# Sixteen-head local attention in two stacks: the blocks of neighbouring tiles in a new order on every engine

## The chip, the cores and the metric

The kernel runs on all 8 cores of one Trainium2 chip. No core talks to another during the run. The time of a run is that of its slowest core, in microseconds of the device.

## What is computed

A batch of 4 sequences of 512 tokens with 128 channels goes through a stack of six layers, a global attention, and the same six layers once more (each time half of the result is added to the input of the stack, behind a normalisation). One layer is a local attention of 16 heads with 64 channels and a gated network of 341 hidden channels. From the reference:

```python
        q = l2norm(q) * qs
        k = l2norm(k) * ksc
        ...
        q = q * cos * scale + rotate_half(q) * sin * scale
        inv = 1.0 / scale
        k = k * cos * inv + rotate_half(k) * sin * inv
        out = local_attention(q, k, v)
        ...
        return a * jax.nn.gelu(gate, approximate=False) @ W2 + b2
```

Local attention looks from a window of 32 tokens at itself and at the window before it, with a softmax over 64 keys. The global attention has 16 heads of 8 channels and sigmoid weights.

## The kernel before

Two cores share a sequence. In stack one a core computes all 512 tokens, which are 4 tiles of 128 to a layer, 24 tiles in all. In stack two it computes only its own 384 tokens, 3 tiles to a layer, 18 tiles. `T` counts the tiles.

`stack(k)` writes one program for each engine. It is a loop over `STEPS`, and in a step `t` the engine works on blocks of three neighbouring tiles, in an order written out by hand, one for stack one (`n == TILES[0]`) and one for stack two (`else`). Each block waits for semaphores that count tiles, so any order that doesn't close a ring of waits gives the same result. An engine runs its blocks strictly in the order written.

The blocks of one tile, in the order of the data:

- `project` and `values` (TensorE, three passes in fp16) write Q, K, V into two banks `proj`; `squares` (ScalarE) and `rotary` (VectorE) read them, `add` (GpSimd) sums up the rotary; `store_v` (ScalarE) copies V.
- The norms of Q (half 0) and K (half 1): `norm2` and `floor_norm` (VectorE), `log_norm` (ScalarE: a logarithm `lnv`, then an exponential `y0`), `inv_norm` (VectorE: `ya`, `yb`, `rn`), `normalise` (GpSimd).
- `turn_qk` (TensorE), `store_qk` (ScalarE), `carry` (GpSimd: the last window of keys), `scores` (TensorE).
- `add_mask` and `row_max` (VectorE), `subtract` (GpSimd), `exps` (ScalarE), `sums` (VectorE), `turn_prob` (TensorE), `store_prob` (ScalarE), `outputs` (TensorE), `scale_out` (VectorE), `turn_out`, `store_out`, `out_product`, `resid1`.
- The gated network: `f_centre`, `f_square`, `f_var`, `f_veps`, `f_rstd`, `f_rep`, `f_scale`, `f_affine`, `f_hidden`, `f_gelu` (ScalarE), `f_gated` (VectorE), `f_w2`, `resid2`; `next_in` (VectorE) splits the result into the fp16 pair that is the input of the same tile in the next layer.
- In stack one `split_next` also splits the weights of the next layer, on ScalarE and VectorE, in three of a layer's four tiles.

ScalarE holds one set of function tables at a time. Two calls in the step load a set by hand: `act.preload_act_table_set(TABLE_EXP)` has the logarithm and the exponential, `act.preload_act_table_set(TABLE_GELU)` has GELU. Where a function stands behind a load whose set lacks it, the build puts a load of its own in front. Copies, squares and the affine step need neither.

## Time and profile before

| | |
|---|---|
| time, median of 2 runs | 1038.54 us (1037.1 to 1039.97) |
| the profiled execution | 1038.4 us |
| its span (slowest core; the others from 1022.2) | 1036.6 us |
| VectorE busy | 825.4 us (80%) |
| TensorE busy | 800.3 us (77%) |
| ScalarE busy | 632.7 us (61%) |
| GpSimd busy | 558.7 us (54%) |
| GELU groups of stack one, first and last | 76.26 and 542.16 us |
| GELU groups of stack two, first and last | 669.69 and 1026.96 us |

The span is the time from the first to the last instruction of that core. Busy time is that of an engine's own instructions; waits are not in it. A step of a stack can be read off as the distance of two neighbouring GELU groups, since each tile has one.

### The profile page before, as it was taken

The numbers are of one execution on the slowest core, as the hardware profiler recorded it, in microseconds if no ns is written. First come the engines' busy times: TensorE is split into PE (matmuls) and PEld (weight loads), VectorE is DVE, ScalarE is ACT, GpSimd is POOL, SyncE is SP. The second block draws the span as 40 slices with busy tenths as digits, with TensorE's granted clock in tenths as the row PEclk, the third lists the DMA queues.
The fourth block names the chain that finished last, engine by engine and source line by source line (L and its number), as shares of the span: only waits on it lengthen the run. The fifth ranks groups of instructions, "written<-read, shape, count | busy, mean of one in ns | idle before, by whom it ended". The sixth has DMA issues, their size and how long they took to land. (4 is left out here: it accounts for less than half of the span.)

```text
span 1036.6 us, 36466 instructions; the slowest of 8 cores (1022.2 to 1036.6 us)
## 1 busy us (share of the span) xinstructions
PE 800.3 (77%) x14858; PEld 586.7 (57%) x14858; DVE 825.4 (80%) x1634; ACT 632.7 (61%) x1275; POOL 558.7 (54%) x560
## 2 busy tenths in 40 slices
PE   3588778878787698889865956877788787878875
PEld 1266556656665476667752223655666565656664
DVE  3999999899899879998735237878889889878852
ACT  2467677767676567756743734665566665666654
POOL 2676576656666556656413006655565556555540
PEclk9999999999999989989997976999999999999997
DMA  8724333432513533322104101132412324121220
GB/s 248 194 61 130 99 103 77 131 100 57 175 43 94 155 84 84 104 58 69 43 1 157 49 1 41 44 114 68 146 46 84 115 66 140 54 84 45 69 55 9
DMA packets 36149, 90.65 MB, mean 87 GB/s; under 512 B 7824, under 2 KB 10384, under 8 KB 32144
## 3 DMA queue, kind: packets, MB, share of 16 engines
q1 hardware_dynamic: 35984, 88.33, 30.5%
q8 instruction: 118, 1.93, 0.7%
q14 instruction: 47, 0.39, 0.1%
HBM read 34.63 MB, written 9.63 MB: 43 GB/s over the span
## 5 line engine op out<-in xcount | busy, mean ns | idle before, releaser
L1033 POOL TENSOR_TENSOR rot<-t 128x512 f32<-128x512 f32 x168 | 218.2, 1309 | 97.7 <-DVE t L846 96.7
L1039 POOL TENSOR_TENSOR qkn<-rot,rn 128x512 f32<-128x512 f32 x168 | 180.6, 1086 | 39.7 <-DVE rn L870 39.6
L1046 POOL TENSOR_TENSOR prob<-prob,smax 128x512 f32<-128x512 f32 x84 | 85.9, 1044 | 142.6 <-DVE smax L883 142.6
L432 PE MATMUL duo<-w_pair,in_hi 128*128 128x512 f16 x252 | 104.7, 416 | 70.2 <-DVE in_lo L829 57.4
L659 ACT ACTIVATE sq<-duo 128x512 f32<-128x512 f32 x168 | 99.4, 593 | 78.9 <-PE duo L434 78.5
L845 DVE TENSOR_TENSOR t<-duo,table 128x512 f32<-128x512 f32 x168 | 113.3, 675 | 31.4 <-issue 24.0
L846 DVE TENSOR_TENSOR t<-duo,table 128x512 f32<-128x512 f32 x168 | 113.9, 678 | 0.0
L523 PEld LDWEIGHTS ps<-oT,lw 128*128 128x128 f32 x672 | 94.6, 220 | 21.6 <-issue 18.9
L434 PE MATMUL duo<-w_pair,in_lo 128*128 128x512 f16 x252 | 104.4, 414 | 0.0
L433 PE MATMUL duo<-w_pair,in_hi 128*128 128x512 f16 x252 | 104.3, 414 | 0.0
L523 PE MATMUL ps<-oT,lw 128*128 128x128 f32 x672 | 97.2, 305 | 7.7 <-ACT oT L690 6.3
L851 DVE TENSOR_REDUCE n<-sq 128x16 f32<-128x1024 f32 x84 | 101.6, 1210 | 0.6
L690 ACT ACTIVATE oT<-duo 128x512 f32<-128x512 f32 x84 | 50.0, 595 | 83.2 <-PE duo L514 82.5
L466 PE MATMUL duo<-ident,qkn 128*128 128x128 f32 x672 | 97.0, 279 | 1.8 <-POOL qkn L1039 1.8
L478 PE MATMUL sv_all<-kT,qT 64*32 64x64 f32 x5376 | 68.2, 225 | 32.2 <-issue 32.1
L466 PEld LDWEIGHTS duo<-ident,qkn 128*128 128x128 f32 x672 | 81.5, 145 | 15.6 <-issue 4.0
L432 PEld LDWEIGHTS duo<-w_pair,in_hi 128*128 128x128 f16 x252 | 28.8, 114 | 99.7 <-DVE in_lo L829 69.6
L478 PEld LDWEIGHTS sv_all<-kT,qT 64*32 64x32 f32 x5376 | 58.8, 105 | 42.9 <-issue 38.1
L679 ACT ACTIVATE prob<-prob 128x512 f32<-128x512 f32 x84 | 52.9, 630 | 42.0 <-POOL prob L1046 41.6
L504 PE MATMUL sv_all<-arena,pT 64*32 64x64 f32 x5376 | 74.5, 229 | 1.5 <-issue 1.5
L504 PEld LDWEIGHTS sv_all<-arena,pT 64*32 64x32 f32 x5376 | 60.1, 108 | 16.3 <-issue 14.7
L877 DVE TENSOR_TENSOR prob<-sv_all,maskf 128x512 f32<-128x512 f32 x84 | 53.7, 680 | 19.2 <-PE sv_all L478 19.2
(129 smaller groups left out, 1725.4 us busy)
## 6 DMA issues: line engine op xcount, KB each, us to landing
arena<-arena SPq DMA_DIRECT2D x252, 128.0 KB
lw<-in_layer_w SPq DMA_DIRECT2D x12, 1045.0 KB, 6.9
arena<-arena SPq DMA_DIRECT2D x168, 64.0 KB
w_stage<-in_wqkv SPq DMA_DIRECT2D x6, 1536.0 KB, 12.5
w_split<-w_pair SPq DMA_DIRECT2D x6, 1536.0 KB, 8.0
w_pair<-w_split SPq DMA_DIRECT2D x6, 1536.0 KB, 7.3
qks<-in_qks SPq DMA_DIRECT2D x1, 768.0 KB, 6.9
rope<-in_rope SPq DMA_DIRECT2D x1, 512.0 KB, 6.3
```

What stands on the lines that cost most here:

```text
L432: pe.matmul(dst, x_hi, w_hi, start=True, stop=False)
L433: pe.matmul(dst, x_hi, w_lo, start=False, stop=False)
L434: return pe.matmul(dst, x_lo, w_hi, start=False, stop=True)
L466: last = pe.transpose(tr[c % 2][:, i * P:(i + 1) * P], qkn[:, c, i * P:(i + 1) * P], ident[:, :])
L478: last = pe.matmul(sv[par][w * WIN:(w + 1) * WIN, pair * KEYS:(pair + 1) * KEYS], qT[r, p, pair, w * WIN:(w + 1) * WIN], kT[r, p, pair, w ...
L504: last = pe.matmul(sv[half_of][w * WIN:(w + 1) * WIN, c:c + DH], pT[r, 4 * par + j, w * WIN:(w + 1) * WIN], vw[r, v, w, c:c + DH], start=T ...
L523: last = pe.matmul(fa[:, 0:P], lw[:, G % 2, c * DIM:(c + 1) * DIM], oT[:, T % 2, c, :], start=c == 0, stop=c == PAIRS - 1)
L845: dve.tensor_tensor(t1[:, b, :].rearrange("p (h d) -> p h d", d=DH), src, cos, ALU.mult)
L846: dve.tensor_tensor(t2[:, b, :].rearrange("p (h k d) -> p h k d", k=2, d=hd), halves, sin, ALU.mult).then_inc(dve_rot, 1)
L851: dve.tensor_reduce(n2[:, 2 * h:2 * h + 2, :], sq[:, 2 * h:2 * h + 2, :].rearrange("p c (h d) -> p (c h) d", d=DH), axis=AX.X, op=ALU.add) ...
L1033: pool.tensor_tensor(rot[:, c, :], t1[:, c % 2, :], t2[:, c % 2, :], ALU.add).then_inc(pool_add, 1)
L1039: pool.tensor_tensor(qkn[:, c, :].rearrange("p (h d) -> p h d", d=DH), rot[:, c, :].rearrange("p (h d) -> p h d", d=DH), rn[:, c, :].unsqu ...
```

## The change

The blocks of a step are written in another order on TensorE, ScalarE, VectorE and GpSimd, in both stacks. No block is added, dropped or rewritten, and no wait. The two table loads by hand are moved as blocks are. On some engines the point at which a step begins is another too, so that a block of `t - 2` in the old text may be the same work as one of `t - 3` in the new. SyncE's program is as it was. The core of the diff, from TensorE (stack one, first piece), ScalarE (both stacks) and VectorE (stack two, last piece):

```diff
-                            values(t, 0)
-                        if in_stack(t - 2):
-                            turn_out(t - 2, 0)
-                        if in_stack(t - 1):
-                            scores(t - 1)
-                        if in_stack(t - 2):
-                            turn_out(t - 2, 1)
-                        if in_stack(t):
                             values(t, 1)
                         if in_stack(t + 1):
...
+                        if in_stack(t - 2):
+                            exps(t - 2, 1)
...
+                        if in_stack(t):
+                            split_next(t)
+                        if in_stack(t - 1):
+                            store_qk(t - 1, 0)
+                        if in_stack(t - 3):
+                            f_gelu(t - 3)
+                        if in_stack(t - 1):
+                            store_qk(t - 1, 1)
...
+                        if in_stack(t - 3):
+                            act.preload_act_table_set(TABLE_EXP)
+                        if in_stack(t):
+                            store_v(t, 0)
                             log_norm(t, 0)
-                            store_v(t, 0)
                         if in_stack(t - 2):
                             store_out(t - 2, 0)
                             store_out(t - 2, 1)
                         if in_stack(t):
                             store_v(t, 1)
+                        if in_stack(t - 2):
+                            act.preload_act_table_set(TABLE_GELU)
                         if in_stack(t + 1):
                             squares(t + 1, 0)
                         if in_stack(t):
                             log_norm(t, 1)
                         if in_stack(t - 1):
                             exps(t - 1, 0)
...
-                            exps(t - 1, 1)
                             store_prob(t - 1, 0)
+                    else:
+                        if in_stack(t - 1):
+                            store_out(t - 1, 1)
+                        if in_stack(t + 1):
+                            log_norm(t + 1, 0)
                         if in_stack(t - 2):
                             act.preload_act_table_set(TABLE_GELU)
-                            f_affine(t - 2)
...
-                        if in_stack(t - 2):
-                            act.preload_act_table_set(TABLE_EXP)
-                    else:
-                        if in_stack(t):
...
-                        if in_stack(t + 1):
-                            squares(t + 1, 2)
-                            log_norm(t + 1, 0)
+                            squares(t + 1, 3)
+                        if in_stack(t - 1):
+                            f_square(t - 1)
                         if in_stack(t):
                             exps(t, 0)
...
+                        if in_stack(t - 1):
+                            f_affine(t - 1)
+                        if in_stack(t):
+                            store_prob(t, 1)
+                        if in_stack(t - 1):
+                            act.preload_act_table_set(TABLE_EXP)
+                            f_gelu(t - 1)
+                        if in_stack(t + 1):
+                            log_norm(t + 1, 1)
...
-                        if in_stack(t + 1):
-                            log_norm(t + 1, 1)
-                        if in_stack(t - 1):
-                            act.preload_act_table_set(TABLE_GELU)
-                            f_gelu(t - 1)
-                            act.preload_act_table_set(TABLE_EXP)
...
+                    else:
+                        if in_stack(t + 1):
+                            inv_norm(t + 1, 0)
+                        if in_stack(t):
+                            row_max(t, 0)
+                        if in_stack(t - 1):
+                            resid1(t - 1)
+                        if in_stack(t):
+                            row_max(t, 1)
```

What this makes of the instructions is shown at three places. Names in the rows are tiles: `lnv` and `y` belong to the norms' logarithm and exponential, `prob` to the scores and their exponentials, `gel` to GELU, `xg` to the affine step, `sq` to the squares, `pT`, `qT`, `kT`, `oT` and `arena` to copies. Line numbers are 2 lower in the new text on ScalarE and 1 higher on VectorE.

ScalarE, stack two, around GELU of one tile. Before:

```order
L684 ACTIVATE pT<-duo 128x512
L715 ACTIVATE xg<-xc,vec 128x128
L671 ACTIVATE lnv<-n2f 128x16
L674 ACTIVATE y<-lnv 128x16
L813 ACT_TABLE_LOAD
L722 ACTIVATE gel<-ps,vec 128x128 x2
L722 ACTIVATE gel<-ps,vec 85x128
L815 ACT_TABLE_LOAD
L702 ACTIVATE qT<-duo 128x512 x2
```

Now:

```order
L677 ACT_TABLE_LOAD
L677 ACTIVATE prob<-prob 128x512 x2
L682 ACTIVATE pT<-duo 128x512
L713 ACTIVATE xg<-xc,vec 128x128
L682 ACTIVATE pT<-duo 128x512
L799 ACT_TABLE_LOAD
L720 ACT_TABLE_LOAD
L720 ACTIVATE gel<-ps,vec 128x128 x2
L720 ACTIVATE gel<-ps,vec 85x128
L669 ACT_TABLE_LOAD
L669 ACTIVATE lnv<-n2f 128x16
L672 ACT_TABLE_LOAD
```

GELU had one load ahead of it and one behind. Now there are two ahead of it, and the logarithm and exponential of the K norm come behind it with a load each.

ScalarE, stack two, from the output's copies to the exponentials. Before:

```order
L690 ACTIVATE oT<-duo 128x4x128 x2
L659 ACTIVATE sq<-duo 128x512
L671 ACTIVATE lnv<-n2f 128x16
L674 ACTIVATE y<-lnv 128x16
L679 ACTIVATE prob<-prob 128x512
L659 ACTIVATE sq<-duo 128x512
```

Now:

```order
L688 ACTIVATE oT<-duo 128x4x128 x2
L669 ACT_TABLE_LOAD
L669 ACTIVATE lnv<-n2f 128x16
L672 ACT_TABLE_LOAD
L672 ACTIVATE y<-lnv 128x16
L784 ACT_TABLE_LOAD
L657 ACTIVATE sq<-duo 128x512 x2
L705 ACTIVATE sqd<-ps 128x128
L707 ACTIVATE xc<-ps 128x128
L677 ACT_TABLE_LOAD
L677 ACTIVATE prob<-prob 128x512 x2
```

There was no load in this stretch, and now there are four. The second squares and the centred squares come ahead of the first exponential, and both exponentials stand side by side.

ScalarE, stack one, from a copy of V to the affine step. Before:

```order
L665 ACTIVATE arena<-duo 128x512
L659 ACTIVATE sq<-duo 128x512
L671 ACTIVATE lnv<-n2f 128x16
L674 ACTIVATE y<-lnv 128x16
L679 ACTIVATE prob<-prob 128x512
L707 ACTIVATE sqd<-ps 128x128
L709 ACTIVATE xc<-ps 128x128
L679 ACTIVATE prob<-prob 128x512
L684 ACTIVATE pT<-duo 128x512
L761 ACT_TABLE_LOAD
L715 ACTIVATE xg<-xc,vec 128x128
```

Now:

```order
L663 ACTIVATE arena<-duo 128x512
L765 ACT_TABLE_LOAD
L657 ACTIVATE sq<-duo 128x512
L669 ACT_TABLE_LOAD
L669 ACTIVATE lnv<-n2f 128x16
L672 ACT_TABLE_LOAD
L672 ACTIVATE y<-lnv 128x16
L677 ACTIVATE prob<-prob 128x512
L657 ACTIVATE sq<-duo 128x512
L705 ACTIVATE sqd<-ps 128x128
L707 ACTIVATE xc<-ps 128x128
L682 ACTIVATE pT<-duo 128x512
```

The load ahead of the affine step is now at the front of this stretch, and the logarithm and the exponential behind it have one each. One exponential has moved behind the copy of the probabilities.

VectorE, stack two, from a Q norm's reduction to `resid1`. Before:

```order
L851 TENSOR_REDUCE n<-sq 128x16
L858 SCALAR_TENSOR_TENSOR n2f<-n 128x16
L877 TENSOR_TENSOR prob<-sv_all,maskf 128x512 x2
L883 TENSOR_REDUCE smax<-prob 128x8 x2
L864 TENSOR_TENSOR ya<-y 128x16
L866 SCALAR_TENSOR_TENSOR yb<-ya,n2f 128x16
L870 SCALAR_TENSOR_TENSOR rn<-yb,y 128x16
L907 TENSOR_TENSOR x<-xs,ps 128x128
```

Now:

```order
L852 TENSOR_REDUCE n<-sq 128x16
L859 SCALAR_TENSOR_TENSOR n2f<-n 128x16
L878 TENSOR_TENSOR prob<-sv_all,maskf 128x512 x2
L865 TENSOR_TENSOR ya<-y 128x16
L867 SCALAR_TENSOR_TENSOR yb<-ya,n2f 128x16
L871 SCALAR_TENSOR_TENSOR rn<-yb,y 128x16
L884 TENSOR_REDUCE smax<-prob 128x8
L908 TENSOR_TENSOR x<-xs,ps 128x128
```

The Q norm's `inv_norm` (`ya`, `yb`, `rn`) has moved ahead of both row maxima, and `resid1` between them. The K norm's `inv_norm`, not shown, has moved from just behind the gating to between the two scalings of the output.

In the whole built program ScalarE has 88 table loads before and 252 after: 49 and 117 in stack one, 37 and 133 in stack two, 1 and 1 at the start, 1 and 1 in the global attention. 53 of them stand between a logarithm and its exponential. The instructions other than table loads are the same in number on every engine.

## Rows read from the trace of the kernel before

**Rows 1.** Busy us (instructions) by stretch, both stacks: PE, PEld, DVE, ACT, POOL; clock, DMA.

```profile
179.28:346.55 167.27, 134.35 (x2778) 103.13 (x2777) 154.63 (x309) 113.97 (x237) 106.65 (x104) 0.97 0.37 104
691.72:974.09 282.37, 225.34 (x4523) 172.56 (x4516) 240.68 (x482) 178.04 (x365) 164.31 (x169) 0.96 0.29 83
```

**Rows 2.** Timeline of ScalarE: the GELU groups at the ends of the stretches.

```profile
179.28 0.87 ACT L722 ACTIVATE gel<-ps,vec 128x128 f32<-128x128 f32 x3
...
346.55 0.87 ACT L722 ACTIVATE gel<-ps,vec 128x128 f32<-128x128 f32 x3
...
691.72 0.87 ACT L722 ACTIVATE gel<-ps,vec 128x128 f32<-128x128 f32 x3
...
974.09 0.87 ACT L722 ACTIVATE gel<-ps,vec 128x128 f32<-128x128 f32 x3
```

**Rows 3.** ScalarE by line, whole span: busy, mean ns, idle before.

```profile
L761 ACT ACT_TABLE_LOAD x24 | 30.8, 1283 | 0.4
...
L813 ACT ACT_TABLE_LOAD x18 | 23.1, 1283 | 0.3
```

**Rows 4.** Timeline of ScalarE, stack two: start, us, instruction, idle before and releaser.

```profile
796.27 0.63 ACT L679 ACTIVATE prob<-prob 128x512 f32<-128x512 f32 x1
...
799.31 1.28 ACT L813 ACT_TABLE_LOAD   x1
800.61 0.87 ACT L722 ACTIVATE gel<-ps,vec 128x128 f32<-128x128 f32 x3
801.50 1.28 ACT L815 ACT_TABLE_LOAD   x1
803.50 1.09 ACT L702 ACTIVATE qT<-duo 128x512 f32<-128x512 f32 x2 [0.72 <-PE duo L466]
```

**Rows 5.** Timeline of VectorE, stack two.

```profile
801.11 0.86 DVE L924 SCALAR_TENSOR_TENSOR hid<-ps,vec,gel 128x128 f32<-128x128 f32 x3
...
802.30 0.17 DVE L870 SCALAR_TENSOR_TENSOR rn<-yb,y 128x16 f32<-128x16 f32 x1
...
803.62 0.34 DVE L931 SCALAR_TENSOR_TENSOR xs<-ps,vec,x 128x128 f32<-128x128 f32 x1
804.00 1.37 DVE L825 CAST in_hi<-xs 64x128 f16<-64x128 f32 x2
805.40 0.67 DVE L829 TENSOR_TENSOR in_lo<-xs,in_hi 64x128 f16<-64x128 f32 x2
807.67 0.69 DVE L845 TENSOR_TENSOR t<-duo,table 128x512 f32<-128x512 f32 x1 [1.60 <-issue]
...
810.08 1.21 DVE L851 TENSOR_REDUCE n<-sq 128x16 f32<-128x1024 f32 x1
...
811.50 1.27 DVE L877 TENSOR_TENSOR prob<-sv_all,maskf 128x512 f32<-128x512 f32 x2
812.70 1.26 DVE L883 TENSOR_REDUCE smax<-prob 128x8 f32<-128x512 f32 x2
```

**Rows 6.** Timeline of TensorE, stack two: scores, output product.

```profile
808.40 1.09 PE L478 MATMUL sv_all<-kT,qT 64*32 64x64 f32 x86
810.45 0.67 PE L478 MATMUL sv_all<-kT,qT 64*32 64x64 f32 x42 [0.96 <-issue]
...
812.55 2.02 PE L523 MATMUL ps<-oT,lw 128*128 128x128 f32 x16 [0.19 <-ACT oT L690]
```

**Rows 7.** Timeline of GpSimd, stack two: the subtraction.

```profile
813.45 2.04 POOL L1046 TENSOR_TENSOR prob<-prob,smax 128x512 f32<-128x512 f32 x2 [1.90 <-DVE smax L883]
```

**Rows 8.** Timelines of ScalarE, VectorE and TensorE, stack one.

```profile
254.79 0.21 ACT L671 ACTIVATE lnv<-n2f 128x16 f32<-128x16 f32 x1 [1.64 <-DVE n2f L858]
...
258.17 2.36 DVE L220 SCALAR_TENSOR_TENSOR w_pair<-w_stage,w_pair 128x512 f16<-128x512 f32 x2
...
267.71 1.48 PE L478 MATMUL sv_all<-kT,qT 64*32 64x64 f32 x128
```

More of the change, by code:

```diff
@@ L734, in act_program @@
                     if n == TILES[0]:
+                        if in_stack(t - 2):
+                            exps(t - 2, 1)
+                        if in_stack(t - 3):
+                            f_affine(t - 3)
+                        if in_stack(t):
+                            squares(t, 2)
+                        if in_stack(t - 2):
+                            store_prob(t - 2, 1)
+                        if in_stack(t):
+                            split_next(t)
[5 more added lines that the diff above has]
+                            store_qk(t - 1, 1)
                         if in_stack(t):
@@ L947, in dve_program @@
                     if n == TILES[0]:
+                        if in_stack(t):
+                            inv_norm(t, 0)
                         if in_stack(t - 1):
@@ L1027, in dve_program @@
                             next_in(t - 1)
+                        if in_stack(t + 2):
+                            rotary(t + 2, 0)
+                            rotary(t + 2, 1)
+                            norm2(t + 2, 0)
+                            floor_norm(t + 2, 0)
+                        if in_stack(t + 1):
+                            add_mask(t + 1)
             def pool_program(pool):
```

190 lines of the change are left out of this document (82 added, 108 removed).

## The prediction, made before the changed kernel ran

> **What bounds the kernel now.** I read the busy time of each engine by stretch first. In eight steps of stack one (179.28 to 346.55 us) VectorE is busy 154.63 of 167.27 us, ScalarE 113.97. In thirteen steps of stack two (691.72 to 974.09 us) VectorE has 240.68 of 282.37 us, ScalarE 178.04 [rows 1]. The ends of these stretches are the starts of GELU groups [rows 2], so a step takes 167.27 / 8 = 20.91 us in stack one and 282.37 / 13 = 21.72 us in stack two. Stack one is close to VectorE's own work (19.3 us a step). Stack two, with three tiles to a layer, has slack on every engine and is held by a chain of waits: ScalarE's GELU, VectorE's gating, residual and input split, TensorE's projection, ScalarE's squares, VectorE's rotary and norm, scores, mask, row maximum, GpSimd's subtraction, exponentials, and the next GELU. The timelines of ScalarE and VectorE are read next, for how long each of these takes and who waits.
>
> ScalarE's idle time is the number that matters here. It is (167.27 - 113.97) / 8 = 6.66 us a step in stack one and (282.37 - 178.04) / 13 = 8.03 us in stack two [rows 1].
>
> **What the change does on paper and in the program.** No tile program changes, but the two hand-written table loads are blocks too, and they moved. In the kernel before, every logarithm and exponential of a step stands between the EXP load and the GELU load. In the changed kernel it does not. Stack one has the GELU load ahead of `log_norm(t, 1)` and `exps`. Stack two has the GELU load ahead of both `exps`, the EXP load directly ahead of `f_gelu`, and no EXP load ahead of any `log_norm`. The built program repairs this with loads of its own, and since these choose a set for one function alone, a logarithm and the exponential behind it get one each. The rows in the part on the change show 2 loads a step before, and now 5 in stack one and 8 in stack two. In the whole program it is 252 loads instead of 88, so 164 more, about 68 of them in stack one and 96 in stack two. TensorE, VectorE, GpSimd and SyncE have the same instructions as before, in other places.
>
> **Price of a load.** Each takes 1283 ns [rows 3]. The work behind it starts 0.01 to 0.02 us after its end: the load of 799.31 ends at 800.59 and GELU starts at 800.61 [rows 4]. So 164 loads are 164 x 1.283 = 210 us of ScalarE. Per step that is 3 x 1.283 = 3.85 us in stack one and 6 x 1.283 = 7.70 us in stack two, both less than the idle time above. Whether they cost anything is a question of place: the load of 801.50 ends at 802.78, and the copy behind it then still waits 0.72 us for TensorE [rows 4], so that one is free today.
>
> The trace shows no further emptying of the engine around a load. The Trainium skill (ScalarE: Activation LUTs, What ACT_TABLE_LOAD costs) gives 1283 ns for the load, which the trace confirms, and about 1380 ns of drain beside it, 2.66 us in all for a switch, which the gap of 0.02 us does not bear out. The same page (Table sets: the hidden batching unit) has a logarithm and an exponential share one load; by that the 53 loads between the two would be absent and 111 would be added, but the rows of the built program have them.
>
> **Stack two, walked through.** Time 0 is the end of one GELU group in the new order, and everything is counted until the end of the next. Durations are those of the rows, a little rounded: load 1.3, exponentials, copies and squares 0.6 [rows 4], logarithm or exponential of a norm 0.2, by the one of stack one [rows 8]; gating to `rn` done 0.5, two scalings 1.15, `resid2` 0.34, `next_in` from 804.00 to 806.07 (2.1), two rotaries 2.4, `norm2` 1.2, `add_mask` 1.27, `row_max` 0.6 each [rows 5]; scores from 808.40 to 811.12 (2.7), output product 2.0 [rows 6]; a subtraction 1.0 [rows 7]. A projection I take at 0.8 and a turn of four blocks at 0.6, by the spacing of the same rows.
>
> With its loads: load, logarithm, load, exponential until 3.1; `inv_norm(t, 1)` 3.6, second scaling 4.3, `resid2` 4.7, `next_in` 6.8; projection 7.7, squares 8.3; two turns and copies of the keys interleaved until 10.1, then the turns of the output, and scores 10.8 to 13.5; mask 14.8. Beside this the rotaries and the norm end at 12.2, and ScalarE runs load, logarithm (12.9), load, exponential (14.5), GELU load (15.8), squares (16.4), so this part of the loads is under the scores and the mask. Then `inv_norm(t + 1, 0)` 15.3, row maximum 15.9; the output product ends at 16.2, `resid1` at 16.5, the centring on TensorE at 17.7, `f_square` at 18.2; load 19.5, exponentials 20.1 and 20.6; turn, replication of the variance (21.0), scaling (21.3), `f_affine` 21.8, copy 22.4; EXP load 23.6, GELU's own load 24.9; GELU ends at 25.8.
>
> The same walk without the six loads: `next_in` at 5.5, scores 9.5 to 12.2, mask 13.5, row maximum 14.6, output product 14.9, `resid1` 15.2, `f_square` 17.0, exponentials 17.6, `f_affine` 19.3, copy 19.9, one load, GELU ends at 22.1. That is within 2% of the 21.72 us that a step takes today, so I give the order itself neither gain nor loss. The difference, 25.8 - 22.1 = 3.7 us, is the cost: of 7.7 us of added loads about half lies on the chain. The stack has 18 tiles, and with 17 steps from GELU to GELU 17 x 3.7 = 63 us. The bounds are 0 (every load falls in an idle gap) and 17 x 7.7 = 131 us.
>
> **Stack one, walked through.** Here VectorE is nearly full, so only what makes it wait counts. The new order puts on ScalarE: copy of V, GELU load, squares, load, logarithm, load, exponential, and the row exponentials behind them. From the end of a GELU group ScalarE has: copies and squares until 2.2, EXP load 3.5, copy of V 4.1, logarithm and exponential 4.6, output copy 5.1, the second one after scores (1.5 us here [rows 8]) at 6.1, copy of V 6.9, GELU load 8.2, squares 8.7, load 10.0, logarithm 10.2, load 11.6, exponential 11.8. VectorE has: gating and scaling 1.6, rotary 2.8, `resid2` 3.3, `norm2` 4.5, `next_in` 5.9, `inv_norm(t + 1, 0)` 6.5, mask 7.8, row maximum, `floor_norm` 8.5, row maximum 9.2, `resid1` 9.4, rotary 10.6, and then waits 1.3 us for that exponential. Before, this logarithm waited for VectorE (1.64 us idle ahead of it [rows 8]). `exps` then follow at 11.8 instead of 9.5, but `sums` comes to its turn only at 16.4, since `split_next` (2.36 us [rows 8]) stands ahead. From `inv_norm` at 12.5 it goes on with `split_next` 14.9, rotary 16.2, scaling 16.4, on ScalarE `f_affine` 16.9, squares 17.4, copy 17.9, its split 19.1, copy 19.6, load 20.9, GELU 21.8. Without the three loads `inv_norm` is over at 11.2 and the walk ends at 20.5: 1.3 us a step. With 23 steps it is 30 us. Its bounds are 0 and 23 x 3.85 = 89 us.
>
> The moves of `f_gelu` behind `split_next` and of `exps(t, 1)` behind `store_prob(t, 0)` lie under `split_next` and rotaries on VectorE and are priced at 0; in the steps without a split (one in four, and all of the last layer) that cover is gone, but VectorE then has 2.4 us less to do. SyncE's queue keeps its order. GpSimd's and TensorE's moves are costed at 0 because both have idle time in both stacks [rows 1]; if `carry` ahead of the last normalisation came late, scores would start 1 us later, inside the range.
>
> **Sum.** The profiled execution took 1038.4 us (span 1036.6, 1.8 around it), beside a median of 1038.54. 1038.4 + 63 + 30 = 1131 us. Against the bounds: 1038 and 1038.4 + 210 = 1249 us.
>
> **Rivals.** (1) The loads hide. 7.70 us a step is under the 8.03 us that ScalarE idles in stack two, 3.85 under 6.66 in stack one. If the loads without a wait (five of the eight in stack two) are issued while ScalarE would have waited anyway, and the order saves a little elsewhere, nothing is lost: 1038 us, or 1030 if `exps` side by side shortens the chain by 0.5 us in 17 steps. For it: the free load of 801.50. Against it: the added loads follow each other on one engine, and the two between row maximum and GELU stand where the engine idles least. It decides at no more than half a microsecond a step left on the chain. (2) Nothing hides: every added load extends its step, 1038.4 + 210 = 1249 us. For it: ScalarE would be (178.04 / 13 + 7.7) = 21.4 us busy in a step of 21.7, and an engine that runs in order and is full passes each delay on. Against it: the walk has 3 to 4 us of the loads under scores and mask. (3) A switch empties the engine for longer when it comes in the middle of other work, and an added load costs twice its length: ScalarE is busy 178.04 / 13 + 6 x 2.57 = 29.1 us a step in stack two and 14.2 + 3 x 2.57 = 21.9 in stack one, and 1038.4 + 17 x 7.4 + 23 x 1.0 = 1187 us is the least, about 1230 with the waits of the walks. [rows 4] speak against it. The 2.66 us of the Trainium skill (ScalarE: Activation LUTs) would be this case. (4) The build's loads do not run, or the count is other than read: the time would be rival 1's.
>
> **How the numbers follow.** Part of the loads on the chain, 1075 to 1200 us: 0.80. All of them or longer ones (rivals 2 and 3), above 1200: 0.11. Between 1059 and 1075: 0.03. Hidden (rivals 1 and 4), within 2% of today, which is about what a measurement of this kernel can tell from no change: 0.05. Faster by more than 2%: 0.01. The range 1075 to 1200 stands for a quarter to three quarters of 210 us, wide enough for either walk to be out by 2 us a step. Slower by over 2%: 0.94.
>
> **What would show it.** In the changed kernel's profile: 252 table loads of 1.28 us; ScalarE's busy time at 633 + 210 = 843 us, above VectorE's unchanged 825; GELU groups 25 to 26 us apart in stack two and 22 apart in stack one; VectorE waiting for the norm's exponential on ScalarE (`ya` for `y`) in both; less ScalarE idle ahead of the copies of the output. Wrong would be steps of 21 us (rival 1), or a stack one that grows as much as stack two, which would say that VectorE's fullness did not shield it.

## The result

The changed kernel takes 1156.58 us (median of 11 runs, 1152.35 to 1175.36) and the kernel before 1039.73 us (10 runs, 1036.63 to 1043.62). The ratio is 1.1128, with a 95% interval of 1.1093 to 1.1162. Forecast were 1131 us and a range of 1075 to 1200. The sign and the cause (table loads on ScalarE) are right. The two terms of the sum are both wrong in size, and in part they offset each other: stack one was to lose 30 us and lost 1 to 13, by the distances between GELU groups and by a run below, and stack two was to lose 63 us and lost 103 to 111. In some executions the cores of one die run at a lower clock and take longer; the ratios leave those out, and the only profile of loads_norms, below, is of one.

### The profile page after: what moved, and what is told of

Read it like the earlier page. It is cut to its first block and busy times, and to the rows that moved or that the text cites. A ratio compares the mean times of both kernels' runs of the same rounds, so it can differ in the third digit from the quotient of the medians.

```text
span 1151.1 us, 36630 instructions; the slowest of 8 cores (1134.6 to 1151.1 us)
## 1 busy us (share of the span) xinstructions
PE 852.7 (74%) x14858; PEld 630.0 (55%) x14858; DVE 753.7 (65%) x1634; ACT 844.8 (73%) x1439; POOL 545.8 (47%) x560
## 5 line engine op out<-in xcount | busy, mean ns | idle before, releaser
L1041 POOL TENSOR_TENSOR qkn<-rot,rn 128x512 f32<-128x512 f32 x168 | 173.7, 1044 | 137.0 <-DVE rn L871 137.0
L432 PE MATMUL duo<-w_pair,in_hi 128*128 128x512 f16 x252 | 109.9, 436 | 81.1 <-DVE in_lo L830 74.5
L488 PE MATMUL duo<-ident,prob 128*128 128x128 f32 x336 | 70.7, 350 | 90.8 <-ACT prob L677 90.7
L466 PE MATMUL duo<-ident,qkn 128*128 128x128 f32 x672 | 119.4, 308 | 21.8 <-ACT qT L700 15.2
L466 PEld LDWEIGHTS duo<-ident,qkn 128*128 128x128 f32 x672 | 90.1, 160 | 48.4 <-ACT qT L700 23.7
L433 PE MATMUL duo<-w_pair,in_hi 128*128 128x512 f16 x252 | 110.2, 437 | 0.0
L488 PEld LDWEIGHTS duo<-ident,prob 128*128 128x128 f32 x336 | 51.8, 182 | 96.6 <-issue 96.6
L523 PE MATMUL ps<-oT,lw 128*128 128x128 f32 x672 | 89.4, 289 | 6.9 <-issue 4.1
L504 PE MATMUL sv_all<-arena,pT 64*32 64x64 f32 x5376 | 81.8, 254 | 5.3 <-ACT pT L682 2.9
L1053 POOL TENSOR_TENSOR rstd<-veps,half_neg 128x1 f32<-128x1 f32 x42 | 23.1, 549 | 128.8 <-DVE veps L913 128.5
L925 DVE SCALAR_TENSOR_TENSOR hid<-ps,vec,gel 128x128 f32<-128x128 f32 (+1 forms) x126 | 36.4, 343 | 60.4 <-ACT gel L720 51.6
```

What stands on the lines that cost most here:

```text
L432: pe.matmul(dst, x_hi, w_hi, start=True, stop=False)
L433: pe.matmul(dst, x_hi, w_lo, start=False, stop=False)
L466: last = pe.transpose(tr[c % 2][:, i * P:(i + 1) * P], qkn[:, c, i * P:(i + 1) * P], ident[:, :])
L488: last = pe.transpose(tr[par][:, i * P:(i + 1) * P], prob[:, T % 2, par, 2 * i:2 * i + 2, :].rearrange("q n k -> q (n k)"), ident[:, :])
L504: last = pe.matmul(sv[half_of][w * WIN:(w + 1) * WIN, c:c + DH], pT[r, 4 * par + j, w * WIN:(w + 1) * WIN], vw[r, v, w, c:c + DH], start=T ...
L523: last = pe.matmul(fa[:, 0:P], lw[:, G % 2, c * DIM:(c + 1) * DIM], oT[:, T % 2, c, :], start=c == 0, stop=c == PAIRS - 1)
```

## The profile after

The first part of the changed kernel's page: busy time, share of the span, instructions.

```profile
span 1151.1 us, 36630 instructions; the slowest of 8 cores (1134.6 to 1151.1 us)
PE 852.7 (74%) x14858; PEld 630.0 (55%) x14858; DVE 753.7 (65%) x1634; ACT 844.8 (73%) x1439; POOL 545.8 (47%) x560
```

ScalarE has 844.8 us, 212 more than before, and stands above VectorE, as forecast. VectorE was to stay at 825 us and has 753.7, though it has the same 1634 instructions. TensorE is busier by 52 us with the same instructions too. Both are explained below.

The table loads of the changed kernel, by line (busy us and mean ns of one). L765, L755, L799 and L784 are the loads by hand, 24 and 18 of each, and L669, L672, L720 and L677 are lines of `log_norm`, `f_gelu` and `exps` where the build put its own:

```profile
L669 ACT ACT_TABLE_LOAD x53 | 68.0, 1283 | 1.0
L672 ACT ACT_TABLE_LOAD x53 | 68.0, 1283 | 4.0
L720 ACT ACT_TABLE_LOAD x41 | 52.6, 1283 | 0.5
...
L765 ACT ACT_TABLE_LOAD x24 | 30.8, 1283 | 0.4
...
L799 ACT ACT_TABLE_LOAD x18 | 23.1, 1283 | 0.3
...
L677 ACT ACT_TABLE_LOAD x17 | 21.8, 1283 | 0.3
```

A load takes 1283 ns whatever stands ahead of it, as in [rows 3]. The four groups of the build's own are 53 + 53 + 41 + 17 = 164.

The same stretches as in [rows 1], from one GELU group to another, 8 steps and 14 steps:

```profile
180.12:347.78 167.66, 138.96 (x2789) 109.81 (x2796) 134.31 (x308) 144.72 (x260) 101.18 (x105) 0.93 0.34 101
702.23:1105.60 403.37, 279.34 (x4885) 210.29 (x4876) 248.53 (x518) 301.59 (x476) 177.43 (x181) 0.85 0.21 61
```

A step of stack one takes 167.66 / 8 = 20.96 us, where it took 20.91. A step of stack two takes 403.37 / 14 = 28.81 us, where it took 21.72. ScalarE's idle time in stack one has shrunk from 6.66 us a step to (167.66 - 144.72) / 8 = 2.87, by nearly the length of the three loads, and the step is no longer for it. But VectorE has 134.31 us of work there instead of 154.63, and that is 2.5 us less a step for the same operations. TensorE's granted clock in stack two is 0.85 instead of 0.96.

One step of stack two on ScalarE, from the end of a GELU group to the next group. It answers to [rows 4] and to the walk in the prediction:

```profile
853.04 0.87 ACT L720 ACTIVATE gel<-ps,vec 128x128 f32<-128x128 f32 x3
853.93 1.28 ACT L669 ACT_TABLE_LOAD   x1
...
856.82 0.22 ACT L672 ACTIVATE y<-lnv 128x16 f32<-128x16 f32 x1
...
862.55 0.60 ACT L657 ACTIVATE sq<-duo 128x512 f32<-128x512 f32 x1 [3.57 <-PE duo L434]
...
866.39 0.60 ACT L688 ACTIVATE oT<-duo 128x512 f32<-128x512 f32 x1 [0.31 <-PE duo L514]
867.01 1.28 ACT L669 ACT_TABLE_LOAD   x1
...
869.89 0.22 ACT L672 ACTIVATE y<-lnv 128x16 f32<-128x16 f32 x1
870.12 1.28 ACT L784 ACT_TABLE_LOAD   x1
...
872.54 0.30 ACT L707 ACTIVATE xc<-ps 128x128 f32<-128x128 f32 x1
872.86 1.28 ACT L677 ACT_TABLE_LOAD   x1
...
877.18 0.60 ACT L682 ACTIVATE pT<-duo 128x512 f32<-128x512 f32 x1
877.80 1.28 ACT L799 ACT_TABLE_LOAD   x1
879.09 1.28 ACT L720 ACT_TABLE_LOAD   x1
880.38 0.87 ACT L720 ACTIVATE gel<-ps,vec 128x128 f32<-128x128 f32 x3
```

All eight loads are there. From the end of GELU at 853.91 to the end of the next at 881.25 it is 27.3 us; the walk had 25.8. The first leg agrees: the exponential of the K norm ends 3.1 us after GELU in both. The squares of 862.55 end 9.2 us after it instead of 8.3, and ScalarE had waited 3.57 us for them. The second output copy ends at 13.1 instead of 11.4, and from there the load, logarithm, load, exponential, load of 867.01 to 871.40 follow each other without a gap. The second copy of probabilities ends 23.9 us after GELU instead of 22.4, and the two loads ahead of GELU have their full length.

TensorE in the same step (the names of its matrices are those of [rows 6]):

```profile
856.36 0.38 PE L434 MATMUL duo<-w_pair,in_lo 128*128 128x512 f16 x1
861.05 0.61 PE L432 MATMUL duo<-w_pair,in_hi 128*128 128x512 f16 x1 [4.32 <-DVE in_lo L830]
861.45 0.63 PE L433 MATMUL duo<-w_pair,in_hi 128*128 128x512 f16 x1
...
866.22 1.48 PE L478 MATMUL sv_all<-kT,qT 64*32 64x64 f32 x128
...
874.93 1.09 PE L488 MATMUL duo<-ident,prob 128*128 128x128 f32 x4 [1.82 <-ACT prob L677]
```

Before the wait of 4.32 us for the input, products of 128x512 follow each other every 0.22 us (856.14 and 856.36 in the trace). Behind it the next one starts 0.40 us after the first: that is the lower of the engine's two levels, 1.2 GHz instead of 2.4. The turn of the probabilities at 874.93 stretches from 0.60 to 1.09 us as well, behind a wait of 1.8 us. The walk had priced both at the full clock. The scores at 866.22 take 1.48 us, and the walk had 2.7, from [rows 6], where one step happened to hold a stall of 0.96 us.

Such stalls inside the scores exist in the changed kernel too. TensorE waits for nothing that the profile shows ("issue"), for 4.03, 4.83 and 5.80 us, in three steps of stack two, and for 1.0 to 1.5 us in two more. The longest:

```profile
750.14 0.89 PE L478 MATMUL sv_all<-kT,qT 64*32 64x64 f32 x39 [5.80 <-issue]
```

These steps take 33 to 34 us. The kernel before has such stalls as well, of 2.2 to 3.7 us in five steps.

VectorE in stack two (702 to 1106 us), who waited for whom (us in total, times, longest):

```profile
DVE ya L865 <- ACT y L672: 39.2, 24, 2.0
DVE t L846 <- issue: 31.3, 14, 2.2
DVE xc L917 <- PE ps L543: 21.6, 14, 1.8
```

`ya` waits for the norm's exponential on ScalarE, as forecast. `t` with "issue" is the rotary behind the late projection and its squares, and `xc` waits for the late turn.

## The experiments

All times are medians, each with its ratio to the kernel before in the same series (95% interval in brackets). For the comparison by stack I take the distance of the first and the last GELU group of each stack in each kernel's own profiled execution, on the slowest core and as the median of all eight cores (the median goes to the last instruction of the last group, 0.5 us further):

| kernel | time, us | ratio | stack one, us | stack two, us | stack one, median | stack two, median |
|---|---|---|---|---|---|---|
| before | 1039.73 | 1 | 465.9 | 357.3 | 459.8 | 354.1 |
| changed | 1156.58 | 1.1128 [1.1093, 1.1162] | 467.3 | 468.3 | 467.1 | 460.6 |
| two_loads | 999.49 | 0.9604 [0.9548, 0.9660] | 412.2 | 375.8 | 411.2 | 364.1 |
| stack1_new | 1055.46 | 1.0125 [1.0086, 1.0164] | 471.2 | 361.2 | 467.9 | 356.2 |
| stack2_new | 1147.72 | 1.0989 [1.0922, 1.1056] | 466.6 | 464.7 | 460.0 | 454.4 |
| old_order_loads | 1198.99 | 1.1521 [1.1471, 1.1570] | 502.2 | 480.2 | 500.7 | 472.5 |
| best_mix | 993.90 | 0.9537 [0.9468, 0.9605] | 412.5 | 359.8 | 412.1 | 355.8 |
| collide | 1010.87 | 0.9683 [0.9587, 0.9778] | 425.1 | 367.8 | 425.6 | 366.8 |
| warm | 1121.50 | 1.0775 [1.0703, 1.0847] | 473.1 | 420.5 | 470.1 | 420.8 |
| loads_gelu | 1039.64 | 1.0003 [0.9975, 1.0032] | 421.3 | 407.7 | 415.1 | 403.0 |
| loads_exps | 1027.30 | 0.9871 [0.9828, 0.9915] | 419.4 | 394.1 | 413.1 | 393.2 |
| loads_norms | 1047.96 | 1.0058 [1.0025, 1.0091] | none | none | none | none |
| new_warm | 987.67 | 0.9482 [0.9430, 0.9535] | 416.6 | 358.2 | 415.6 | 349.7 |
| new_warm_gelu | 1009.63 | 0.9719 [0.9679, 0.9758] | 422.5 | 367.5 | 413.5 | 368.3 |

The distances of the slowest core are those of one core in one execution, and the same stack one differs by some 10 us between kernels that don't change it (412 to 422 us). The medians of the eight cores differ by 4.4 us there (411.2 to 415.6), by 2.1 us for the old stack two (354.1 to 356.2) and by 2.7 us for the new one with 2 loads a step (364.1 and 366.8). So they are the better measure, and the differences by stack below are theirs where nothing else is said.

### two_loads: the new order with the loads where they were

```diff
-                        if in_stack(t - 2):
-                            act.preload_act_table_set(TABLE_GELU)
                         if in_stack(t + 1):
                             squares(t + 1, 0)
...
                         if in_stack(t - 3):
+                            act.preload_act_table_set(TABLE_GELU)
                             f_gelu(t - 3)
...
-                        if in_stack(t - 2):
-                            act.preload_act_table_set(TABLE_GELU)
                         if in_stack(t + 1):
                             squares(t + 1, 2)
...
-                            act.preload_act_table_set(TABLE_EXP)
+                            act.preload_act_table_set(TABLE_GELU)
                             f_gelu(t - 1)
+                            act.preload_act_table_set(TABLE_EXP)
```

> The new order on every engine in both stacks, with the GELU load directly ahead of GELU and the EXP load behind it (stack one: behind the key copies), which leaves 88 table loads. Theory A (the prediction's: the loads are the whole cost, the order is worth nothing): 1039 us, steps of 20.9 us in stack one and 21.7 in stack two. Theory B (the order is a gain in stack one, because VectorE's short operations no longer meet GpSimd's, 19.3 us of work a step falling to 16.8, and the loads ate it): 1005 to 1020 us, steps of 19.5 us or less in stack one. Theory C (the new order is itself slow in stack two, and the loads cost less than it seems): 1060 us or more, steps above 23 us in stack two.

It takes 999.49 us, 4.0% less than the kernel before. So the order by itself is a gain of 40 us and the 164 loads cost 1156.6 - 999.5 = 157 us, or 0.96 us each. Theory A, which is the prediction's, falls: the loads cost far more than its 93 us, and the order is not neutral. Theory B holds in stack one, though the time is below its 1005 to 1020 us: the order gives 48.6 us there. In stack two there is something of theory C: the order takes 10.0 us back (18.5 us on the slowest core, where TensorE's granted clock in stack two is 0.87; on six of the others it is 0.93 to 0.97).

The stretches from the first to the next-to-last GELU group of both stacks on the slowest core, before, in two_loads and in the changed kernel, with the columns of [rows 1]:

```profile
76.26:530.77 454.51, 371.14 (x7602) 287.42 (x7601) 403.32 (x812) 304.87 (x631) 277.54 (x273) 0.95 0.34 92
669.69:1014.61 344.92, 275.17 (x5536) 211.65 (x5530) 284.93 (x575) 215.85 (x440) 194.55 (x200) 0.96 0.29 82
```

```profile
77.14:477.28 400.14, 356.20 (x7559) 279.30 (x7562) 348.00 (x807) 304.49 (x626) 265.44 (x274) 0.99 0.36 104
615.24:979.28 364.04, 296.89 (x5544) 227.32 (x5543) 274.79 (x575) 221.13 (x442) 196.02 (x202) 0.87 0.28 78
```

```profile
75.70:530.94 455.24, 376.38 (x7560) 299.23 (x7562) 351.18 (x807) 386.27 (x692) 264.48 (x273) 0.92 0.31 92
673.99:1129.49 455.50, 316.60 (x5573) 239.06 (x5559) 273.70 (x573) 339.75 (x537) 195.27 (x201) 0.85 0.22 62
```

In stack one VectorE's work falls from 403.32 to 348.00 us, by 55.3 us, and the stretch from 454.51 to 400.14, by 54.4 us. VectorE was busy for 89% of that stretch, and the time saved is the work saved. In the changed kernel the work is as low (351.18 us), but the stretch is back at 455.24 us: its loads cost 55 us (56 by the medians). That is why its stack one looked untouched.

### stack1_new and stack2_new: one stack at a time

In stack1_new the `else` branches of all four engines are the old ones. In stack2_new it is the first branches that are the old ones, and the `else` branches stay as in the changed kernel. The first lines of stack1_new that differ from the changed kernel:

```diff
                 for t in STEPS:
                     if n == TILES[0]:
...
                     else:
                         if in_stack(t):
+                            turn_qk(t, 1)
                             values(t, 1)
+                            turn_qk(t, 2)
...
```

> The new order in stack one alone, with its 5 loads a step; stack two as before. The recorded prediction has stack one at +30 us, so 1069 us. By the two traces (steps of 20.9 and 20.96 us) it costs +0 to +6 us: 1039 to 1046 us, and the whole loss comes from stack two.

> The new order in stack two alone, with its 8 loads a step; stack one as before. The recorded prediction has +63 us, so 1102 us. By the two traces it is +110 to +115 us: 1150 to 1155 us. If the two stacks don't add up to the changed kernel's +117 us, something passes between them, such as the clock.

The first takes 1055.46 us. It is 1.25% over the kernel before, some 13 us (9 to 17 by the interval), more than the 0 to 6 us expected from one profile and about half of the recorded 30. The second takes 1147.72 us, 9.89% over, or 103 us, a little under what was expected and far above the recorded 63. Together they give 11.1%, and the changed kernel has 11.3%: the stacks add up, and nine tenths of the loss are stack two's.

### old_order_loads: the old order with the new places of the loads

```diff
                             store_v(t, 1)
+                        if in_stack(t - 2):
+                            act.preload_act_table_set(TABLE_GELU)
...
-                            act.preload_act_table_set(TABLE_GELU)
                             f_affine(t - 2)
...
                             log_norm(t + 1, 0)
+                        if in_stack(t - 2):
+                            act.preload_act_table_set(TABLE_GELU)
...
-                            act.preload_act_table_set(TABLE_GELU)
-                            f_gelu(t - 1)
                             act.preload_act_table_set(TABLE_EXP)
+                            f_gelu(t - 1)
```

> The old order, with only the two hand-written table loads moved to the places that they have in the new order, so that the built program has 249 loads instead of 88 (5 and 8 a step). If the loads cost the same whatever the order: as the changed kernel, 1150 to 1160 us. Theory B: more than the changed kernel in stack one (steps of 22 to 23.5 us, since the old order has no gain to set against them), so 1165 to 1200 us in all. If the order, and not the loads, makes stack two slow: under 1100 us.

It takes 1198.99 us, within what theory B gave. Moving three calls costs 159 us without any change of order, so the loads are more than the whole loss. The new order with such loads is 42 us faster (1156.6 against 1199.0), about the 40 us that it gives by itself, but that likeness holds only for the sum: it gives 33.6 us in stack one and 11.9 us in stack two, where by itself it gives 48.6 and takes 10.0. By stacks, 68 loads cost 41 us in the old stack one (0.60 us each) and 94 loads cost 118 us in the old stack two (1.26 us each, nearly their full length). In the new order it is 56 us for 68 (0.82 each) and 96.5 us for 96 (1.0 each).

### collide: why VectorE has less to do in stack one

VectorE's groups of stack one (180 to 347 us) whose mean changed most, first in the kernel before, then in the changed one (x count, busy us, mean ns of one):

```profile
L220 DVE SCALAR_TENSOR_TENSOR w_pair<-w_stage,w_pair 128x512 f16<-128x512 f32 x12 | 14.2, 1222 | 0.0
...
L866 DVE SCALAR_TENSOR_TENSOR yb<-ya,n2f 128x16 f32<-128x16 f32 x16 | 10.8, 676 | 0.5
...
L825 DVE CAST in_hi<-xs 64x128 f16<-64x128 f32 x16 | 10.1, 630 | 0.4 <-issue 0.3
```

```profile
L220 DVE SCALAR_TENSOR_TENSOR w_pair<-w_stage,w_pair 128x512 f16<-128x512 f32 x12 | 7.7, 684 | 0.0
...
L826 DVE CAST in_hi<-xs 64x128 f16<-64x128 f32 x16 | 3.4, 215 | 0.1
...
L867 DVE SCALAR_TENSOR_TENSOR yb<-ya,n2f 128x16 f32<-128x16 f32 x16 | 2.8, 174 | 0.5
```

L220 is the weight split, L825 (then L826) the fp16 half of the next input, L866 (then L867) `yb` of `inv_norm`. They fall from 1222 to 684, from 630 to 215 and from 676 to 174 ns: (14.2 + 10.8 + 10.1 - 7.7 - 2.8 - 3.4) / 8 = 2.65 us a step. In the kernel before, one `yb` runs from 269.23 to 270.36 us, and one of GpSimd's rotary additions ends at 270.32. It is so all over stack one (76 to 531 us): 21 of the 42 `yb` take 1.12 to 1.20 us, each ends 0.02 to 0.04 us behind an operation of GpSimd, and the other 21 take 0.17. In two_loads all 42 take 0.17 us, and none of them overlaps GpSimd's work. The three groups together fall from 84.5 to 32.6 us there, 51.9 of the 55.3 us. Not every meeting counts: `yb` of 280.22 us takes 0.17 beside GpSimd's operation on 128x1 elements (280.19 to 280.74). The Trainium skill (SBUF — State Buffer, Who interferes with whom) says that VectorE and GpSimd share one pair of ports to the memory, that an operation of VectorE with two inputs there, or in its two-port mode, needs it, and that the second to issue stands still until the first is over. To test it, collide is two_loads with one more operation on GpSimd, put where GpSimd was idle; it writes a tile that nobody reads:

```diff
                             subtract(t - 1, 0)
                             subtract(t - 1, 1)
+                            pool.tensor_tensor(spare[:, 1, :], spare[:, 0, :], spare[:, 0, :], ALU.add)
```

> As the new order with 2 loads a step, and in stack one GpSimd has one more addition of 128x512 on a spare tile behind the two subtractions of each step, where it was idle for 1.8 us while VectorE splits weights. No other work waits for its result. If VectorE's short-form operations wait for the end of GpSimd's operation (theory B): the weight split goes from 0.68 us to about 1.2 us each for one or both of the two, 0.6 to 1.2 us a step in 15 steps, 8 to 20 us more than the 999 us without it. If VectorE's shorter times come from something else: under 3 us more.

It takes 1010.87 us, 11.4 us more than two_loads, but the intervals of the two ratios overlap, so the steps have to decide: in stack one they take 19.0 us instead of 18.2, or 18.0 instead of 17.2, wherever nothing else disturbs them, up to the last layer. On the slowest core, from the first to the next-to-last GELU group, VectorE's work grows by 12.7 us (360.70 against 348.00) and the stretch by 13.4 (413.56 against 400.14). The victim is not the weight split, as expected, but `yb` ahead of it. VectorE and GpSimd in collide, and the same two operations of VectorE in two_loads:

```profile
303.73 0.17 DVE L865 TENSOR_TENSOR ya<-y 128x16 f32<-128x16 f32 x1
303.94 0.96 DVE L867 SCALAR_TENSOR_TENSOR yb<-ya,n2f 128x16 f32<-128x16 f32 x1
...
301.83 2.04 POOL L1048 TENSOR_TENSOR prob<-prob,smax 128x512 f32<-128x512 f32 x2
303.83 1.04 POOL L1083 TENSOR_TENSOR spare<-spare 128x512 f32<-128x512 f32 x1
```

```profile
295.56 0.17 DVE L863 TENSOR_TENSOR ya<-y 128x16 f32<-128x16 f32 x1
295.76 0.17 DVE L865 SCALAR_TENSOR_TENSOR yb<-ya,n2f 128x16 f32<-128x16 f32 x1
```

`yb` starts at 303.94 and ends at 304.90. GpSimd's added operation runs from 303.83 to 304.87. Without it `yb` takes 0.17 us. So an operation of VectorE on 128x16 elements is held until GpSimd's is over, and stack one gets longer by what is held. For `yb` this is shown by the edit. For the casts and the weight split, 31 of the 55 us, it rests on the two traces: in the kernel before every pair of them overlaps GpSimd's work, and in two_loads none does. The traces agree with this rule of the Trainium skill, but for the meetings with the small operation on 128x1 elements.

### loads_gelu, loads_exps, loads_norms: the six loads of stack two by place

Each is two_loads with a part of the six added loads of a step of stack two. In loads_gelu:

```diff
+                            act.preload_act_table_set(TABLE_EXP)
                             act.preload_act_table_set(TABLE_GELU)
                             f_gelu(t - 1)
```

In loads_exps:

```diff
+                        if in_stack(t - 2):
+                            act.preload_act_table_set(TABLE_GELU)
                         if in_stack(t + 1):
                             squares(t + 1, 2)
```

In loads_norms:

```diff
                             f_gelu(t - 1)
-                            act.preload_act_table_set(TABLE_EXP)
```

> The new order with 2 loads a step, and in stack two one more (EXP) directly ahead of the GELU load, 18 in all. This is one of the six that the changed kernel adds to a step there. By the prediction's walk it stands on the chain with its full length: 17 x 1.3 = 22 us over the 999 us without it. If it is covered by TensorE's hidden products: under 10 us.

> The new order with 2 loads a step, and in stack two the GELU load ahead of the second squares and the EXP load ahead of the exponentials, 34 more. By the walk the first is partly under the mask (0.3 of 1.3 us on the chain) and the second is fully on it: 17 x 1.6 = 27 us over 999 us. If both are exposed, since in typical steps the scores take 1.48 us and not 2.7: 17 x 2.6 = 44 us.

> The new order with 2 loads a step, but in stack two no EXP load behind GELU, so that each logarithm and its exponential have one each: 44 more, one of three a step behind GELU and two at the Q norm. By the walk the one behind GELU is on the chain (1.3 us), the two at the Q norm are under scores and mask with all but 0 to 1 us: 17 x 1.8 = 31 us over 999 us. If all are exposed: 17 x 3.9 = 66 us. The three places together should give the 91 us by which the changed kernel's stack two is longer than that with 2 loads, if they add up.

Over the 999.5 us without them: 18 loads ahead of GELU cost 40 us (2.2 us each), 34 ahead of the squares and the exponentials 28 us (0.8 each), 44 at the norms 48 us (1.1 each). No place is free. In stack two alone the first two are 38.9 and 29.1 us. Under scores and mask, where the walk had put nearly two loads a step, the norms' three cost 48 us instead of 31. The three places give 116 us together, more than the 96.5 us that all of them cost in the changed kernel, so the parts don't add up. And 18 loads of 1.28 us are 23 us of ScalarE. Something else must be lost with them.

### warm, new_warm, new_warm_gelu: TensorE's clock

warm is the changed kernel with work on constants in TensorE's idle time of stack two; its results are read by nobody:

```diff
+                def keep_busy(count):
+                    for _ in range(count):
+                        pe.matmul(fb[:, 3 * P:4 * P], mean_w[:, :], ident[:, :], start=True, stop=True)
...
                             values(t, 1)
                         if in_stack(t + 1):
+                            keep_busy(14)
                             project(t + 1, 0)
```

> The changed kernel with 14 products of constants on TensorE ahead of the first projection in stack two, where it was idle for 4.3 us of each step and then ran at half its clock. Its other work is unchanged. If the half clock behind the idle time is part of the loss: projections 0.22 us apart instead of 0.42, the squares behind them start 0.7 to 1.5 us earlier after the input, steps of 26.0 to 26.8 us instead of 27.4, 10 to 25 us less than the 1156 us of the changed kernel. If the clock is no part: 1156 us, or a little more where the products run late.

It takes 1121.50 us, 35 us less than the changed kernel, more than expected. TensorE and ScalarE in a step of it:

```profile
873.18 3.29 PE L453 MATMUL ps<-ident,mean_w 128*128 128x128 f32 x28
877.34 0.39 PE L432 MATMUL duo<-w_pair,in_hi 128*128 128x512 f16 x1 [0.86 <-DVE in_lo L835]
877.56 0.38 PE L433 MATMUL duo<-w_pair,in_hi 128*128 128x512 f16 x1
```

```profile
878.19 0.60 ACT L662 ACTIVATE sq<-duo 128x512 f32<-128x512 f32 x1 [3.10 <-PE duo L434]
```

The 28 halves of the 14 products fill 3.29 us of the wait, and the projections behind it start 0.22 us apart instead of 0.40. Steps take 25.0 to 26.0 us instead of 27.2 to 27.8, so some 1.9 us of a step was TensorE at its lower level on the chain. Its granted clock in stack two is 0.92 instead of 0.85. The Trainium skill (TensorE: Matmul & The Clock Gate, What's actually happening) has the same two levels, 1.2 and 2.4 GHz, set by how busy the engine has been of late. The long stalls inside the scores are absent from this profile between the GELU groups of stack two (the longest left is 0.89 us), and that is a part of the 35 us too.

new_warm is two_loads with ten such products, and new_warm_gelu is new_warm with the added load of loads_gelu:

> The new order with 2 table loads a step in both stacks, and 10 products of constants on TensorE ahead of the first projection in stack two, where it was idle for up to 2.9 us a step. With TensorE at its full clock behind them, and without the stalls of 3 us inside the scores (they were absent in the changed kernel with such products): stack two at 20.5 to 21 us a step instead of 21.4 on average, 975 to 990 us in all, at or below the mix of the two orders (994 us). If the order in stack two is slow for another reason than the clock: 995 to 1002 us.

> The same with one more load (EXP) a step ahead of GELU in stack two, 18 in all. Without the products these 18 loads cost 40 us, which is more than their own 23 us. If the rest was TensorE's clock and its stalls, the difference to the kernel without the load is now 17 x 1.3 = 22 us. If a load costs 2.2 us by itself: 40 us.

new_warm takes 987.67 us, 12 us less than two_loads. TensorE's wait for the input in stack two (us in total, times, longest), in two_loads and in loads_gelu:

```profile
PE duo L432 <- DVE in_lo L828: 30.1, 15, 2.9
...
PE duo L432 <- DVE in_lo L829: 48.6, 15, 3.4
```

The same in new_warm and in new_warm_gelu:

```profile
PE duo L432 <- DVE in_lo L833: 4.7, 9, 0.7
...
PE duo L432 <- DVE in_lo L834: 16.0, 15, 1.2
```

The added work costs nothing, and the undisturbed steps are 20.5 to 20.9 us, as short as in the old order. Stack two takes 349.7 us, under the 354.1 of the old order, so what the new order loses there by itself, 10 us, it gets back when TensorE is kept busy. The stalls inside the scores did not go away: the profile has a step of 27.0 us and one of 25.0, with stalls of up to 3.8 us. That part of the expectation was wrong, and why warm had no long ones stays open. new_warm_gelu takes 1009.63 us, 22.0 us more than new_warm (18 to 31 by the two intervals); in stack two it is 18.6 us, or 1.1 us a step. The same 18 loads cost 40 us without the products, 38.9 of them in stack two. So a load on the chain costs about its length of 1.28 us, and the other 20 us is TensorE waiting longer ahead of its work and coming back at its lower level. By the rows the load makes the waits longer in both pairs. Without the products they reach 3.4 us, and the granted clock of stack two falls from 0.945 to 0.91 (medians of the eight cores). With them the longest is 1.2 us, and the clock stays at 0.99.

### best_mix: the better order of each stack

The four engines' first branches are those of two_loads, the `else` branches those of the kernel before:

```diff
                         if in_stack(t - 3):
+                            act.preload_act_table_set(TABLE_GELU)
                             f_gelu(t - 3)
...
                     else:
                         if in_stack(t):
                             store_qk(t, 0)
                             store_qk(t, 1)
                             store_v(t, 1)
```

> The new order with 2 table loads a step in stack one, the old order in stack two. If the two stacks add up (between their first and next-to-last GELU groups the order gave 54 us back in stack one and took 19 us in stack two): 1040 - 54 - 3 = 980 to 986 us, faster than both kernels and than the new order with 2 loads in both stacks. If the new order's stack two is not really slower and its steps there were chance: 995 to 1005 us.

It takes 993.90 us, a ratio of 0.9537, and beats both kernels. Expected were 980 to 986, worked out from 19 us that the order takes in stack two. By the medians of eight cores it takes 10, and the measured stack two is 8.3 us shorter than that of two_loads (355.8 against 364.1). That fits the gain of 6 us over two_loads, which is itself within the intervals. new_warm has the lowest ratio, 0.9482 [0.9430, 0.9535], which lies below the interval of two_loads and overlaps that of best_mix. Either can be kept, and the old stack two with such products was not tried.

## Why the prediction was right in sign and wrong in its terms

**The count of the loads and their price.** Right: 252 loads of 1283 ns, no drain behind them, ScalarE at 844.8 us against 843 forecast. Rival 3 is out, since with TensorE kept busy a load on the chain costs 1.1 to 1.3 us (new_warm_gelu), and the work behind a load starts 0.01 to 0.02 us after its end. Rival 4 is out by the count.

**"I give the order itself neither gain nor loss."** This step failed. The order is worth -40 us (two_loads): -48.6 in stack one and +10.0 in stack two. For stack one the walk took VectorE's durations as fixed, though [rows 5] and [rows 8] show operations stretched by GpSimd: the casts of 1.37 us for two and the weight split of 2.36 us for two. What they take alone is in that trace too, 0.42 and 1.36 us for two by the shortest of each (209 and 682 ns). The forecast's "VectorE's unchanged 825" failed with it, at 753.7.

**The term of stack one, 30 us.** The wait of VectorE for the norm's exponential is real (`ya` waited 1.51 us in most steps, 1.3 forecast). But the loads cost 56 us there, 2.3 us a step and not 1.3, and the order gave 49 back. Measured as a whole, stack one is +7 us by the medians of the cores, +1.4 us on the slowest, and +13 us in stack1_new.

**The term of stack two, 63 us.** It measured 103 to 111 us, of which 96.5 are the loads and 10 the order. The step that failed is the difference 25.8 - 22.1 = 3.7 us. Its base of 22.1 us held 2.7 us of scores, taken from a step with a stall, and was checked against the mean of 21.72, which holds such steps too. An undisturbed step of before is 20.8 us. With scores of 1.48 us the loads of the Q norm have less to hide under, and loads_norms shows that they cost. The other part is TensorE's lower clock behind its longer waits, which no step of the walk had: 35 us in the whole kernel by warm, part of it the stalls.

**The sum and the range.** That 1131 us comes within 26 us of 1156.58 is in part luck. The loads were priced at 93 us and cost 157, the order at nothing and gave 40, and the two errors have opposite signs. The range is also wider below than its reason: a quarter of 210 us gives 1091 us as its lower end, not 1075.

**The rivals.** Rival 1, that ScalarE's idle 8.03 us a step covers 7.70 us of loads, fell: loads_gelu shows that the smallest part of them has a price. Rival 2, every load at its full length, would have been 1249 us. It is too high for the kernel (157 of 210 us), but in the old order's stack two it is just right (118 us for 94 loads of 1.283 us, which are 121).

## What to carry to other kernels

When a hand-written order is changed, table loads are not blocks like the others: they must enclose the functions that need them, and the first thing to compare is the number of loads in the built program. A reordering is to be judged with its loads put right, or a gain of 4% is read as a loss of 11%. A walk along a chain should start from an undisturbed step, take the durations that operations have when no other engine holds them up, and ask for each engine that will wait longer whether it comes back slower.

## What the runs showed of the hardware that was not expected

- VectorE's `yb` on 128x16 elements takes 0.17 us alone and 0.96 us when GpSimd has just begun an operation of 1.04 us; it ends 0.03 us after GpSimd's. In stack one of the kernel before, 21 of 42 are held so.
- TensorE comes back at half its clock after a wait of 4.32 us. With its lower level the chain was 1.9 us longer a step, and 14 products of constants in the wait take 35 us off the whole kernel, with the stalls. Ten take 12 us off the one with 2 loads a step.
- TensorE stalls for 2 to 6 us inside the 128 small products of the scores in some steps, waiting for nothing that the profile shows. Before and best_mix have them with the same number of products left (34, 4, 12 and 20), and changed, two_loads and loads_gelu share others (39, 9 and 25). So they seem to belong to places in the program; what causes them was not tried.
